# Attention block on one core: f32r products for the turned maxima, softmax denominators moved behind the last values of a half

## The chip, the core and the metric

The kernel runs on one core of a Trainium2 chip. The metric is the device time of one execution in microseconds (us). PE is the matrix engine, PEld its weight loads, DVE the vector engine, ACT the scalar engine, POOL GpSimd, and SP the engine that issues most loads and stores.

## What is computed

One transformer block for 4 sequences of 1024 tokens of width 512, with an adaptive norm ahead of the attention (16 heads of 32) and ahead of a mixture of 16 experts (2 for each token). Cut to what the change touches:

```
qkv = h @ W_qkv.T;  q, k, v = split(qkv);  q, k = rope(q), rope(k)
att = where(causal, q @ k.T / sqrt(32), -inf)
y   = softmax(att) @ v
out = y @ W_o.T
```

## The kernel before, in words

**Stages.** The attention of all sequences comes first, then the routing and the experts. The change touches only the attention.

**Groups, steps and pairs.** Heads are worked on four at a time: 4 sequences x 4 groups of heads are 16 groups `i`. A group has 24 steps `n`, and `step = 24 * i + n`. In each step the scores of one pair are made: 128 keys (`kt`) by up to 512 queries (`qc`) for two heads (`hp`), in two banks of PSUM (`score_columns`, lines 533 and 538; 538 adds the mask to a diagonal block by an f32r product of the mask with the identity). ACT takes their exponential (line 684) into one of four `probs` buffers. Each even step PE adds the products of the last two steps with the values (`values`, line 556). Steps 0 to 7 are the first half of a group (queries 0 to 511), steps 8 to 23 the second half.

**Denominators.** The exponentials are summed over keys into `prob_sum`, the even steps by POOL (line 1130), the odd ones by DVE (line 940). When a half is done, `denominators` (line 568) sums over the 128 partitions by four products with ones, ACT takes logarithm and exponential of the negative (lines 751 and 757), and DVE scales the output (`scale_output`, line 874). ACT copies the unscaled output out of its bank in `take_output` (line 745). The table `TAKE` says at which step a half's output is taken: one step after its last pair, steps 8 and 24. `DEN` is one step later.

**Maxima.** The shift of each softmax is found a group ahead: `score_rows` (line 505) makes scores query by query, two blocks a step, and DVE takes their maxima (lines 844 and 847). For each half, `parts_of_shift` puts them into `max_tok` as a high part rounded to f32r (line 863) and the rest (line 866). `turn_max` (line 515) transposes four tiles of `max_tok` to rows, and ACT writes these rows below the queries (`rows_of_max`, line 738), so that the scores of the next group come out shifted. Halves are combined at steps 9 and 25 and turned a step later.

**Projection.** In 8 steps of each group `project` (line 483) makes q, k and v of 128 tokens of the next group; ACT copies the values (line 717), DVE and POOL rotate q and k (lines 912, 917 and 1144), PE turns them two steps later (`turn`, line 492), ACT and DVE split them in parts (lines 727 and 898) and SP moves them by way of DRAM into `stack_t`. In the last group of a sequence the output projection of the one before (line 580) and the norms of the next come in between (line 891 makes the low part of a norm, line 882 its statistics, line 1138 scales the output weights on POOL).

**What sets the order.** Each engine runs one loop over the steps and does, in a fixed order of `if step in TABLE` lines, what the tables name. Nothing reorders this. PSUM has a ring of 7 banks: `uses_of` lists all uses of a step in PE's order, `place_uses` gives each the bank handed out longest ago, and `bank_free` makes PE wait until the use before it has been read.

PE's loop over a step, as far as it matters:

```
if 0 <= step < STEPS * GROUPS: score_columns(step)
if step in SCORE: score_rows(..., SCORE[step][1])
if step in NORM_C: first_norm(...)
if step in TURN: turn(...)
if step in MAX_TURN: turn_max(...)
if step in DEN: denominators(...)
...
if ... step % 2 == 0: values(step - 1)
if step in SCORE: score_rows(..., SCORE[step][1] + 1)
if step in PROJECT: project(...)
```

Of the kernel before, what the change touches and what calls it, by code (L numbers as in the profile page):

```python
# [19 lines left out]
P = 128  # L20
NT = L // P
TT = B * NT
C = D // P
HG = 4
# [5 lines left out]
MROW = 3 * DH  # L30
# [29 lines left out]
TURN = {step + 2: it for step, it in PROJECT.items()}  # L60
# [7 lines left out]
TAKE = {STEPS * i + n + 1: (i, qc) for i in range(GROUPS) for n, qc in CHUNK_END.items()}  # L68
DEN = {step + 1: iq for step, iq in TAKE.items()}
SECOND = {second_step(b, t): (b, t) for b in range(B) for t in range(NT)}  # L70
# [39 lines left out]
def uses_of(step):  # L110
    uses = [("columns", 2 * step), ("columns", 2 * step + 1)] if 0 <= step < STEPS * GROUPS else []
    if step in SCORE:
        uses.append(("max", NM * SCORE[step][0] + SCORE[step][1]))
    for kind, table in (("norm", NORM_C), ("turn", TURN), ("max_turn", MAX_TURN), ("den", DEN), ("out", OUT_FROM),
                        ("second_t", SECOND_T), ("logits", SECOND_L)):
        if step in table:
            major, minor = table[step]
            uses.append((kind, (2 if kind in ("max_turn", "den") else NT) * major + minor))
    if step in SCORE:
        uses.append(("max", NM * SCORE[step][0] + SCORE[step][1] + 1))  # L120
    if step in PROJECT:
        uses.append(("project", NT * PROJECT[step][0] + PROJECT[step][1]))
    return uses
# [20 lines left out]
BANK, BEFORE = place_uses()  # L144
# [6 lines left out]
def adaln_block(nc, x, w_qkv_t, w_o_t, wg_t, bal, w1, w2, c_t, w_mod, ident, mask, rope, k_ones,  # L151
# [13 lines left out]
    with ctx:  # L165
# [47 lines left out]
        with ExitStack() as part:  # L213
            def sb(name, shape, dt=f32):
                return part.enter_context(nc.sbuf_tensor(name, shape, dt))
# [32 lines left out]
            neg_all = sb("neg_all", [P, NT // 2, HG])  # L248
            max_tok = sb("max_tok", [P, NT // 2, MROW + 2 * HG])
            c_sb = sb("c_sb", [P, C, B])  # L250
# [68 lines left out]
            with nc.Block() as block:  # L319
# [112 lines left out]
                def _(pe):  # L432
# [77 lines left out]
                    def turn_max(i, half):  # L510
                        use = ("max_turn", 2 * i + half)
                        pe.wait_ge(parts_of_max, 2 * (2 * i + half + 1))
                        bank_free(use)
                        for t in range(NT // 2):
                            mm = nc.tensor.transpose(ring[0:MROW + 2 * HG, BANK[use], t * P:t * P + P],
                                                     max_tok[:, t, :], ident_f[:, :])
                        mm.then_inc(max_ps, 1)
# [117 lines left out]
                    for step in TIMELINE:  # L635
# [15 lines left out]
                        if step in MAX_TURN:  # L651
                            turn_max(*MAX_TURN[step])
                        if step in DEN:
                            denominators(*DEN[step])
                        if step in HALF_OUT:
# [8 lines left out]
                        if 0 <= step - 1 < STEPS * GROUPS and step % 2 == 0:  # L664
                            values(step - 1)
                        if step in SCORE:
                            score_rows(SCORE[step][0], SCORE[step][1] + 1)
# [4 lines left out]
                def _(act):  # L672
# [122 lines left out]
                    for step in TIMELINE:  # L795
# [21 lines left out]
                        if step in TAKE:  # L817
                            take_output(*TAKE[step])
                        if step in DEN:
                            logarithm(*DEN[step])  # L820
                            reciprocal(*DEN[step])
                        if step in PROJECT:
# [7 lines left out]
                def _(dve):  # L830
# [20 lines left out]
                    def parts_of_shift(i, half):  # L851
                        u = 2 * i + half
                        neg = neg_all[:, :, :] if half else neg_max[:, 0, :, :]
                        dve.wait_ge(s_max, NM * i + HALF_MAXES[half])
                        if half:
                            if i:
                                dve.wait_ge(parts_of_max, 4 * i)
                            nc.vector.tensor_tensor(neg, neg_max[:, 1, :, :], neg_max[:, 2, :, :], ALU.min)\
                                .then_inc(neg_all_ready, 1)
                            dve.wait_ge(neg_all_ready, i + 1)  # L860
                        if u:
                            dve.wait_ge(max_ps, u)
                        nc.vector.tensor_copy(max_tok[:, :, MROW:MROW + 2 * HG:2].bitcast(f32r), neg)\
                            .then_inc(parts_of_max, 1)
                        dve.wait_ge(parts_of_max, 2 * u + 1)
                        nc.vector.tensor_tensor(max_tok[:, :, MROW + 1:MROW + 2 * HG:2], neg,
                                                max_tok[:, :, MROW:MROW + 2 * HG:2], ALU.subtract).then_inc(parts_of_max, 1)

# [162 lines left out]

                    nc.vector.memset(max_tok[:, :, :], 0.0)
                    nc.vector.memset(c_wide[:, :, B:P // C], 0.0)
# [14 lines left out]
                    for step in TIMELINE:  # L1048
# [30 lines left out]
                        if step in SCORE:  # L1079
                            maximum(SCORE[step][0], SCORE[step][1] + 1)  # L1080
                        if step in DEN:
                            scale_output(*DEN[step])
                        if step in PROJECT:
# [602 lines left out]
```

## Time and profile before

| | |
|---|---|
| median of three runs | 1687.25 us (1685.73 to 1687.4) |
| the profiled execution | 1683.36 us |
| its span, first to last instruction | 1681.6 us |
| granted PE clock, mean over the span | 0.94 |
| busy in the span: PE, DVE, ACT, POOL | 1437.2, 1244.7, 835.3, 759.4 us |

In the profile a row of the timeline is one instruction, or several alike in one row with their count (x4). Busy time of PE is modelled, since matmuls are pipelined: a row's duration reaches beyond the start of the next. An f32 matmul counts as two instructions (x8 for four products), a transpose as one. Names stand as written<-read, and what stands in brackets behind a row is the time for which its engine was idle before it and what ended that.

### The profile page before, as it was taken

Reading aid. Unit: us, or ns where it says so; the run is one execution under the profiler, and the core shown is the slowest. Engines: PE = TensorE matmul, PEld = TensorE weight load, DVE = VectorE, ACT = ScalarE, POOL = GpSimd, SP = SyncE. Lnnn points to the kernel's source line nnn. Section 1 sums busy time; section 2 is a strip of 40 time slices with the busy share of each in tenths; the row PEclk is TensorE's granted clock in tenths of the full one; section 3 lists DMA queues with packets and bytes.
Section 4 is the critical chain, followed back from the end, with each engine's and each line's share of the span. In section 5 each row is a group of like instructions: output and inputs, shape, how many; then the busy total and the mean of one; then the engine's idle time right before and its main releaser. Section 6 shows DMA issues by size and latency. Waiting matters only on the chain. (4 is left out here: it accounts for less than half of the span.)

```text
span 1681.6 us, 27971 instructions
## 1 busy us (share of the span) xinstructions
PE 1437.2 (85%) x8739; PEld 1052.8 (63%) x8739; DVE 1244.7 (74%) x2931; ACT 835.3 (50%) x1418; POOL 759.4 (45%) x677
## 2 busy tenths in 40 slices
PE   5679998899999879999988999999873999999900
PEld 3557675566567655757666666775341999999800
DVE  3577777687777768777777777778758777777787
ACT  4324547534354654345466434555423666666522
POOL 2245445342434535233544433354525677777500
PEclk9899999999999989999999999999995999999955
DMA  6544443544344353424446342434644554444399
GB/s 215 176 147 150 132 144 89 163 120 151 101 132 133 100 163 113 157 84 130 119 115 179 114 151 88 120 95 148 228 161 163 163 182 156 148 143 144 119 348 382
DMA packets 128530, 255.07 MB, mean 152 GB/s; under 512 B 15633, under 2 KB 67345, under 8 KB 127905
## 3 DMA queue, kind: packets, MB, share of 16 engines
q1 hardware_dynamic: 104192, 184.46, 35.5%
q0 software_dynamic: 13952, 48.25, 8.5%
q10 hardware_dynamic: 10272, 20.97, 3.5%
q8 instruction: 57, 0.93, 0.2%
q14 instruction: 57, 0.46, 0.1%
HBM read 167.60 MB, written 86.02 MB: 151 GB/s over the span
## 5 line engine op out<-in xcount | busy, mean ns | idle before, releaser
L684 ACT ACTIVATE probs<-ring 128x1024 f32<-128x1024 f32 (+3 forms) x384 | 310.2, 811 | 197.4 <-PE ring L538 126.6
L505 PE MATMUL ring<-stack_t 96*128 96x512 f32 (+3 forms) x768 | 290.3, 402 | 19.1 <-DMA stack_t<-stack_dram 11.6
L1144 POOL TENSOR_TENSOR rope_a<-rope_a,rope_b 128x256 f32<-128x256 f32 x128 | 127.7, 998 | 347.2 <-DVE rope_b L917 340.2
L483 PE MATMUL ring<-w_parts,h_hi 128*128 128x384 f32 x1024 | 275.5, 351 | 9.3 <-DVE neg_max L847 4.0
L847 DVE CUSTOM_DVE_ANT_0 ring<-ring,later_b 128x384 f32<-128x384 f32 (+3 forms) x512 | 247.1, 496 | 23.1 <-PE ring L505 21.7
L533 PE MATMUL ring<-stack_t 128*128 128x512 f32 (+3 forms) x768 | 241.8, 372 | 22.0 <-ACT probs L684 12.1
L505 PEld LDWEIGHTS ring<-stack_t 96*128 96x128 f32 x768 | 142.1, 193 | 169.9 <-issue 69.2
L1130 POOL TENSOR_TENSOR prob_sum<-prob_sum,probs 128x1024 f32<-128x1024 f32 (+3 forms) x128 | 229.0, 1789 | 24.1 <-ACT probs L684 23.1
L483 PEld LDWEIGHTS ring<-w_parts,h_hi 128*128 128x128 f32 x1024 | 191.4, 197 | 17.4 <-issue 12.1
L844 DVE TENSOR_REDUCE neg_max<-ring 128x1 f32<-128x512 f32 x256 | 174.8, 683 | 11.8 <-PE ring L505 11.8
L483 PE MATMUL ring<-w_parts,h_lo 128*128 128x384 f32 x512 | 177.5, 347 | 0.0
L533 PEld LDWEIGHTS ring<-stack_t 128*128 128x128 f32 x768 | 141.1, 192 | 49.9 <-issue 17.8
L556 PE MATMUL y_ps<-probs,side 128*32 128x512 f32 (+3 forms) x1536 | 167.2, 508 | 2.3 <-ACT probs L684 2.3
L912 DVE TENSOR_TENSOR rope_a<-ring,trig 128x256 f32<-128x256 f32 x128 | 54.2, 424 | 146.7 <-ACT side L717 146.5
L1497 PE MATMUL up_ps<-xg_t,w_now 128*128 128x128 f32 x1280 | 157.7, 277 | 0.0
L1497 PEld LDWEIGHTS up_ps<-xg_t,w_now 128*128 128x128 f32 x1280 | 151.0, 194 | 0.1
L1558 DVE TENSOR_TENSOR w_lo<-w_sb,w_hi 128x1024 fp32r<-128x1024 f32 x80 | 98.3, 1228 | 60.8 <-ACT w_hi L1532 44.3
L717 ACT COPY side<-ring 128x128 f32<-128x128 f32 x128 | 33.7, 263 | 211.0 <-PE ring L483 210.6
L1456 POOL DMA_INDIRECT xg<-h_dram,rows_of x80 | 116.1, 1451 | 29.4 <-issue 23.8
L940 DVE TENSOR_TENSOR prob_sum<-prob_sum,probs 128x1024 f32<-128x1024 f32 (+3 forms) x128 | 124.8, 975 | 0.0
L1465 POOL DMA_INDIRECT y_dram<-side,rows_of x80 | 92.9, 1162 | 62.8 <-DVE side L1568 57.7
L580 PE MATMUL ring<-w_out,y_t 128*128 128x512 f32 x256 | 116.0, 595 | 5.9 <-DVE y_t L874 5.9
(191 smaller groups left out, 2551.0 us busy)
## 6 DMA issues: line engine op xcount, KB each, us to landing
stack_t<-stack_dram SPq DMA_DIRECT2D x384, 128.0 KB, 3.3
stack_dram<-parts SPq DMA_DIRECT2D x64, 512.0 KB, 2.7
w_parts<-w_dram SPq DMA_DIRECT2D x24, 768.0 KB, 7.1
w_sb<-y_dram SPq DMA_DIRECT2D x32, 512.0 KB, 8.4
w_sb<-w SPq DMA_DIRECT2D x22, 512.0 KB, 5.7
x_in<-x SPq DMA_DIRECT2D x32, 256.0 KB, 3.7
x<-x SPq DMA_DIRECT2D x32, 256.0 KB, 3.6
x_dram<-x SPq DMA_DIRECT2D x32, 256.0 KB, 2.9
```

Of the source, the lines that this page charges most:

```text
L483: mm = nc.tensor.matmul(ring[:, BANK[use], 0:384], lhs[:, c, cols], rhs[:, c, :], start=(k == 0), stop=(k == len(products) - 1))
L505: nc.tensor.matmul(ring[:, BANK[use], 0:width], stack_t[0:MROW, i % 2, 0, h, qt * P:qt * P + P], stack_t[0:MROW, i % 2, 1, h, kc * 512:kc ...
L533: mm = nc.tensor.matmul(ring[:, bank, q0:QC], stack_t[:, i % 2, 1, h, kt * P:kt * P + P], stack_t[:, i % 2, 0, h, qc * QC + q0:(qc + 1) * QC],
L556: mm = nc.tensor.matmul(y_ps[DH * h:DH * h + DH, q0:QC], v_tok[:, i % 2, kt, h, :], probs[:, (step - 1 + h // 2) % PROBS, h % 2, q0:QC], s ...
L684: nc.scalar.activation(probs[:, step % PROBS, :, q0:QC], ring[:, bank:bank + 2, q0:QC], ACT.Exp)\
L844: nc.vector.tensor_reduce(neg_max[:, which, t, h:h + 1], ring[:, BANK[use], 0:width], AX.X, ALU.max, negate=True).then_inc(s_max, 1)
L847: nc.vector.tensor_tensor_reduce(ring[:, BANK[use], 0:width], ring[:, BANK[use], 0:width], later_b[:, QC - width:QC], -1.0, 3e38, ALU.add, ...
L940: nc.vector.tensor_tensor(total[:, :, q0:QC], then[:, :, q0:QC], now[:, :, q0:QC], ALU.add)\
L1130: nc.gpsimd.tensor_tensor(total[:, :, q0:QC], then[:, :, q0:QC], now[:, :, q0:QC], ALU.add)\
L1144: nc.gpsimd.tensor_tensor(rope_a[:, t % 2, :], rope_a[:, t % 2, :], rope_b[:, :], ALU.add)\
L1456: pool.indirect_dma_start(out=xg[:, s % 4, :], out_offset=None, in_=h2_dram, in_offset=bass.IndirectOffsetOnAxis(ap=rows_of[:, 1, s:s + 1] ...
L1497: mm = nc.tensor.matmul(up_ps[:, j, f * P:f * P + P], w1_now[:, j, c, f * P:f * P + P], xg_t[:, j, c, :], start=(c == 0), stop=(c == C - 1))
```

## The change

Two edits:

1. `turn_max` multiplies the tiles of `max_tok` with the identity as f32r products, instead of f32 transposes. For that `max_tok` is f32r, and the low part is rounded where DVE writes it; the subtraction reads the high part as f32, and `max_tok` is zeroed as u32.
2. `DEN` is gone: denominators, logarithm, reciprocal and scaling belong to the step in `TAKE`, one earlier. On PE they stand behind `values`, ahead of the second `score_rows` and `project`. On ACT logarithm and reciprocal follow `take_output` directly. On DVE `scale_output` stands behind the step's second maximum. In `uses_of` the denominators' bank is handed out in the new order, and so later uses get other banks: the banks of 733 of 1984 uses change.

```diff
-DEN = {step + 1: iq for step, iq in TAKE.items()}
...
-    for kind, table in (("norm", NORM_C), ("turn", TURN), ("max_turn", MAX_TURN), ("den", DEN), ("out", OUT_FROM),
-                        ("second_t", SECOND_T), ("logits", SECOND_L)):
+    for kind, table in (("norm", NORM_C), ("turn", TURN), ("max_turn", MAX_TURN), ("out", OUT_FROM),
+                        ("second_t", SECOND_T), ("logits", SECOND_L), ("den", TAKE)):
...
-            max_tok = sb("max_tok", [P, NT // 2, MROW + 2 * HG])
+            max_tok = sb("max_tok", [P, NT // 2, MROW + 2 * HG], f32r)
...
-                            mm = nc.tensor.transpose(ring[0:MROW + 2 * HG, BANK[use], t * P:t * P + P],
-                                                     max_tok[:, t, :], ident_f[:, :])
+                            mm = nc.tensor.matmul(ring[0:MROW + 2 * HG, BANK[use], t * P:t * P + P],
+                                                  max_tok[:, t, :], ident_r[:, :], start=True, stop=True)
...
-                        if step in DEN:
-                            denominators(*DEN[step])
                         if step in HALF_OUT:
...
                             values(step - 1)
+                        if step in TAKE:
+                            denominators(*TAKE[step])
                         if step in SCORE:
...
                             take_output(*TAKE[step])
-                        if step in DEN:
-                            logarithm(*DEN[step])
-                            reciprocal(*DEN[step])
+                            logarithm(*TAKE[step])
+                            reciprocal(*TAKE[step])
...
-                        nc.vector.tensor_copy(max_tok[:, :, MROW:MROW + 2 * HG:2].bitcast(f32r), neg)\
+                        nc.vector.tensor_copy(max_tok[:, :, MROW:MROW + 2 * HG:2], neg)\
                             .then_inc(parts_of_max, 1)
...
-                                                max_tok[:, :, MROW:MROW + 2 * HG:2], ALU.subtract).then_inc(parts_of_max, 1)
+                                                max_tok[:, :, MROW:MROW + 2 * HG:2].bitcast(f32), ALU.subtract).then_inc(parts_of_max, 1)
...
-                    nc.vector.memset(max_tok[:, :, :], 0.0)
+                    nc.vector.memset(max_tok[:, :, :].bitcast(u32), 0)
...
-                        if step in DEN:
-                            scale_output(*DEN[step])
+                        if step in TAKE:
+                            scale_output(*TAKE[step])
```

The order on PE at the end of a first half, before (the group whose denominators start at 792.16; y_ps is the bank of the values, `prob_sum,ones` are the denominators, `w_parts` the projection):

```order
L556 MATMUL y_ps<-probs,side 32x128 x4
L505 MATMUL ring<-stack_t 128x512
L483 MATMUL ring<-w_parts,h_hi 128x384 x2
...
L483 MATMUL ring<-w_parts,h_lo 128x384
L533 MATMUL ring<-stack_t 128x512 x2
L505 MATMUL ring<-stack_t 128x512
L568 MATMUL ring<-prob_sum,ones 32x512 x4
L505 MATMUL ring<-stack_t 128x128
L533 MATMUL ring<-stack_t 128x512 x2
L505 MATMUL ring<-stack_t 128x512
L492 MATMUL ring<-ident_r,rope_a 128x128 x2
L515 MATMUL ring<-ident_r,max_tok 104x128 x4
```

and in the changed kernel, where a line number is one lower:

```order
L555 MATMUL y_ps<-probs,side 32x128 x4
L567 MATMUL ring<-prob_sum,ones 32x512 x4
L504 MATMUL ring<-stack_t 128x512
L482 MATMUL ring<-w_parts,h_hi 128x384 x2
...
L482 MATMUL ring<-w_parts,h_lo 128x384
L532 MATMUL ring<-stack_t 128x512 x2
L504 MATMUL ring<-stack_t 128x512
L504 MATMUL ring<-stack_t 128x128
L532 MATMUL ring<-stack_t 128x512 x2
L504 MATMUL ring<-stack_t 128x512
L491 MATMUL ring<-ident_r,rope_a 128x128 x2
L514 MATMUL ring<-ident_r,max_tok 104x128 x4
```

The denominators moved from behind the projection and the next step's scores to ahead of them; the turn of the rotated heads and of the maxima stayed.

The order on DVE at the end of a second half, before (`y_t<-y_t,ring` is the scaling; `max_tok` the parts of the maxima):

```order
L847 ISA ring,neg_max<-ring,later_b 128x512
L847 ISA neg_max 128x1
L847 ISA ring,neg_max<-ring,later_b 128x128
L847 ISA neg_max 128x1
L858 TENSOR_TENSOR neg_all<-neg_max 128x16
L863 CAST max_tok<-neg_all 128x4x4
L866 TENSOR_TENSOR max_tok<-neg_all,max_tok 128x4x4
L898 TENSOR_TENSOR parts<-ring,parts 128x2x128
L847 ISA ring,neg_max<-ring,later_b 128x128
L847 ISA neg_max 128x1
L874 TENSOR_TENSOR y_t<-y_t,ring 128x512
```

and in the changed kernel, where a line number is two lower:

```order
L845 ISA ring,neg_max<-ring,later_b 128x512
L845 ISA neg_max 128x1
L872 TENSOR_TENSOR y_t<-y_t,ring 128x512
L845 ISA ring,neg_max<-ring,later_b 128x128
L845 ISA neg_max 128x1
L856 TENSOR_TENSOR neg_all<-neg_max 128x16
L861 CAST max_tok<-neg_all 128x4x4
L864 TENSOR_TENSOR max_tok<-neg_all,max_tok 128x4x4
L896 TENSOR_TENSOR parts<-ring,parts 128x2x128
L845 ISA ring,neg_max<-ring,later_b 128x128
L845 ISA neg_max 128x1
```

The scaling moved from behind the parts of the maxima to ahead of them. In a first half it moved from behind a step's last maximum to behind that of the step before, ahead of the rotation.

## Rows read from the trace of the kernel before

**Rows 1.** Window: its us, busy us (count) of PE, PEld, DVE, ACT, POOL; clock, DMA
```profile
130.00:1240.00 1110.00, 1031.49 (x6114) 701.49 (x6114) 835.83 (x2205) 559.05 (x933) 484.55 (x427) 0.98 0.44 133
```
**Rows 2.** Groups by form, PE, the turned maxima (busy us, mean ns, idle before)
```profile
L515 PE MATMUL ring<-ident_r,max_tok 128*104 128x128 f32 x128 | 20.1, 280 | 7.7 <-DVE max_tok L866 4.8 <-DVE h_lo L891 3.0
```
**Rows 3.** Timeline of PE, f32r products of 128 columns (start us, us, engine)
```profile
614.93 0.22 PE L533 MATMUL ring<-stack_t 128*128 128x128 f32 x1
614.99 0.27 PE L538 MATMUL ring<-ident_r,mask_r 128*128 128x128 f32 x1
615.10 0.27 PE L533 MATMUL ring<-stack_t 128*128 128x128 f32 x1
```
**Rows 4.** Timeline around the end of a first half
```profile
788.91 0.50 PE L505 MATMUL ring<-stack_t 96*128 96x512 f32 x1
789.00 0.42 DVE L940 TENSOR_TENSOR prob_sum<-prob_sum,probs 128x256 f32<-128x256 f32 x1
...
791.57 0.27 ACT L717 COPY side<-ring 128x128 f32<-128x128 f32 x1 [1.63 <-PE ring L483]
...
792.16 1.07 PE L568 MATMUL ring<-prob_sum,ones 128*32 128x512 f32 x8
...
793.16 0.33 PE L505 MATMUL ring<-stack_t 96*128 96x128 f32 x1
...
793.55 0.18 DVE L866 TENSOR_TENSOR max_tok<-neg_max,max_tok 128x16 f32<-128x16 f32 x1
...
794.30 0.60 PE L515 MATMUL ring<-ident_r,max_tok 128*104 128x128 f32 x4
```
**Rows 5.** Timeline around the end of a second half
```profile
829.01 0.41 DVE L940 TENSOR_TENSOR prob_sum<-prob_sum,probs 128x256 f32<-128x256 f32 x1
829.15 0.50 PE L505 MATMUL ring<-stack_t 96*128 96x512 f32 x1
...
830.55 0.33 DVE L847 CUSTOM_DVE_ANT_0 ring<-ring,later_b 128x128 f32<-128x128 f32 x1
830.57 1.06 PE L568 MATMUL ring<-prob_sum,ones 128*32 128x512 f32 x8
...
831.22 0.18 DVE L866 TENSOR_TENSOR max_tok<-neg_all,max_tok 128x16 f32<-128x16 f32 x1
...
832.42 0.61 PE L515 MATMUL ring<-ident_r,max_tok 128*104 128x128 f32 x4
...
833.00 0.69 DVE L874 TENSOR_TENSOR y_t<-y_t,ring 128x512 f32<-128x512 f32 x1 [0.67 <-ACT ring L757]
```
**Rows 6.** Timeline around the end of a first half with a norm
```profile
546.41 0.50 PE L505 MATMUL ring<-stack_t 96*128 96x512 f32 x1
...
547.41 0.42 DVE L940 TENSOR_TENSOR prob_sum<-prob_sum,probs 128x256 f32<-128x256 f32 x1
...
552.62 0.69 DVE L891 TENSOR_TENSOR h_lo<-ring,h_hi 128x512 fp32r<-128x512 f32 x1 [1.15 <-ACT h_hi L710]
...
555.00 0.33 PE L505 MATMUL ring<-stack_t 96*128 96x128 f32 x1
```
**Rows 7.** Timeline, a subtraction on DVE beside POOL's scaling of weights
```profile
632.65 2.35 POOL L1138 TENSOR_TENSOR w_out<-w_out,x 128x1024 f32<-128x1024 f32 x1
632.76 2.27 DVE L866 TENSOR_TENSOR max_tok<-neg_max,max_tok 128x16 f32<-128x16 f32 x1
...
635.09 0.64 PE L515 MATMUL ring<-ident_r,max_tok 128*104 128x128 f32 x4 [1.42 <-DVE max_tok L866]
```
**Rows 8.** Timeline around the end of a second half with logits
```profile
688.93 0.18 DVE L866 TENSOR_TENSOR max_tok<-neg_all,max_tok 128x16 f32<-128x16 f32 x1
...
690.98 0.39 PE L515 MATMUL ring<-ident_r,max_tok 128*104 128x128 f32 x2
```
**Rows 9.** Timeline, the output projection behind a turn
```profile
720.84 3.70 PE L580 MATMUL ring<-w_out,y_t 128*128 128x512 f32 x8 [1.24 <-DVE y_t L874]
```
**Rows 10.** Timeline, DVE behind a change of sequence
```profile
617.30 0.69 DVE L882 BATCH_NORM_STATS2 stats<-x_in 128x6 f32<-128x512 f32 x1 [4.68 <-DMA x_in<-x]
```

## The prediction

> **What bounds the kernel now.** I read the busy time by stretch first, then the timeline around four denominators, then the groups by form. In the attention part, from 130 to 1240 us, PE is busy 1031 of 1110 us and its clock stands at full speed nearly throughout [rows 1]; DVE has 836 us of work, ACT 559, POOL 485. So PE sets the pace, its queue is in order, and what decides is each place at which PE reaches an instruction before its input is there. The whole effect of this change lies in that stretch: 32 denominators and 32 turns of maxima, one of each per half of a group.
>
> **The turned maxima.** 128 transposes of 104x128, with f32 operands [rows 2], become 128 f32r matmuls. Four of them take 0.60 us, the last of them its own 0.27, so one starts each 0.11 us [rows 2, 4]. The trace has no f32r matmul with 104 weights. The nearest are 128x128 ones with a fresh weight load each: where two follow each other so, they start 0.11 us apart [rows 3], no better than the transposes. The other bound is the 0.06 us from one start to the next where the load was already done (614.93 to 614.99, [rows 3]); 4 x 0.05 x 32 is 6.4 us. I take 1.3 us, 0.04 a turn, since every one of the four loads its own weights, and keep 0 and 6.4 as ends. (The Trainium skill, "TensorE: Matmul & The Clock Gate", section on LDWEIGHTS, has a load last as long as its columns at 1.2 GHz: 104 columns would be 87 ns, an estimate of 22 ns less each and 2.8 us in all.) The low part is now rounded where it is written, by the same instruction of 16 elements (0.18 us, [rows 5]): nothing. The zeroing at the start is one instruction either way.
>
> **The denominators of a first half.** They stood behind the projection and the next step's scores; now they stand right behind the last values. They read sums that DVE makes, and DVE is behind PE there. PE is free at 788.91, the sum runs from 789.00 to 789.42 [rows 4], so with 0.06 for the semaphore (as from 635.03 to 635.09, [rows 7]) the denominators start at 789.48: PE stands 0.57 us. They hold PE for 1.00 us (792.16 to 793.16, [rows 4]), and the projection behind them comes 1.57 us later. Nothing is lost yet by those 1.00 us, since they are gone from the next step. But the projection feeds ACT's copy (791.57), then the rotation and a maximum on DVE, then the parts of the maxima, which DVE finishes at 793.73; PE turned them at 794.30. The denominators were the cover of that chain. Without it the parts are there at 795.30, and PE turns them at 795.36: **1.06 us late**. ACT's copy, logarithm and reciprocal move ahead of the next exponential, but wait for less than the projection takes, and DVE's scaling fits in its wait for the projection: both cost nothing. Such a place occurs 6 times (denominators at 136.82, 195.73, 491.11, 792.16, 1088.61 and 1147.16): 6.4 us.
>
> Three first halves (250, 546, 847 us) have the norm of the next batch in them. There the sum is done at 547.83, 1.42 after PE is free at 546.41 [rows 6], so with the semaphore PE stands 1.49 us; the low part of the norm follows the projection by way of ACT and moves from 552.62 by 2.45 us, to an end at 555.77, and a row of scores that now takes that bank can start at 555.83 instead of 555.00. That is 0.85 each, 2.6 us. Three more (at 335, 635, 931 us) have DVE's subtraction held for 2.27 us while POOL works on the output weights, and PE waits 1.42 [rows 7]. The sum is early there, so only the 1.00 counts; both chains hang on the rotation and move together, so the collision stays: 3 x 1.0 = 3.0 us. Three (419, 719, 1015 us) stand before an output projection which waited 1.24 us [rows 9], because its bank had been the denominators'. In the new placement its bank was a row of scores'. The turn comes 0.5 us later, but the 1.24 goes: 3 x -0.75 = -2.2 us. The sixteenth first half waits for a slow sum both times: 0.
>
> **The denominators of a second half.** PE is free at 829.15, the sum is done at 829.42 [rows 5], the denominators start at 829.48, 0.33 late. The larger cost is on DVE: scaling now stands ahead of the row and of the parts of the maxima, not behind them. It starts 2.43 us after the denominators do (830.57 to 833.00, [rows 5]), which is 831.91, and holds DVE 0.61 until the next. From that row (830.55) to the subtraction (831.22) it took 0.67, and 0.18 for the subtraction. So the parts are ready at 833.37 and PE turns them at 833.43 instead of 832.42: **1.0 us late**, the 0.33 being inside it. 8 places, 8.0 us. With logits in between (390, 688, 985 us) PE reached the turn 1.87 us after the parts were there [rows 8], and only the wait for the sum stays: 3 x 0.4 = 1.2 us. The three at the change of batch (302, 599, 899 us) shift by 1.0 too, but a few steps on DVE waits 4.68 us for a load of x [rows 10]. SP issues it from its own queue, before the delayed work, so I take its landing not to move: 0. The last batch's gives 0.6, the very last 0.
>
> **The sum**: 6.4 + 2.6 + 3.0 - 2.2 + 8.0 + 1.2 + 0.6 = 19.6; less 1.3 is **18.3 us slower**. The profiled execution took 1683.4 us and would become 1701.7; it lies 0.2% under the median of the three runs, 1687.25, so for a median I say **1705**. A measurement of this kernel tells some 0.2%, 3.4 us, from no change. Behind each place I carry the delay on, since every engine's next work hangs on PE's there. If a third is made up in PE's 78 us of waits and the turns give 6.4, it is 1687.25 + 13.1 - 6.4 = 1694; if the four places that I cost at 0 to 0.6 cost 1.0 each, the turns give nothing, and two ties come on top, 1715.
>
> **Rivals.**
> (a) Faster, 0.12. DVE ends the parts of the maxima before PE gets to the turn, and the waits that stand there now go. They are 3.0 us behind the low part of a norm, whose bank the turn took, and 4.8 behind the parts themselves [rows 2], and 1.24 at each of three output projections [rows 9]: with 6.4 from the turns 3.0 + 4.8 + 3.7 + 6.4 = 17.9, 1669.3 us. For it: the old norm bank and output bank are indeed given up. Against: the parts had 0.57 us in hand in a first half and 1.02 in a second, and are to come 1.57 and 1.97 later. It decides from the point where that hand is the larger.
> (b) No change to 5 us slower, 0.12, 1687 to 1692. The order moves, but PE's 78 us of waits take the delay up. Against: in the stretches at 788 and 829 PE has next to none for ten steps.
> (c) Dearer, 0.08, some 1719. The long ties of DVE and POOL as at 632.76 [rows 7] come about at new places, 2.1 us each (2.27 less 0.18); seven of them are 14.7, and 1705 + 14 is 1719. Longer standing may also let the clock fall.
> (d) Faster by the clock, 0.02. The granted clock is 0.98 over the part [rows 1], which is 22 of 1110 us; had the transposed turns brought that about, all of it back would be 1665. Against: the turns in [rows 4] run at the 2.4 GHz level, 0.11 us each, and are 20 of the 1031 us of PE [rows 2]. (The Trainium skill, "TensorE: Matmul & The Clock Gate", Part 4, says that transposes do not count as a busy PE for the clock. By that rule turning them into matmuls helps, and the transposes of x, h and the rotated heads stay what they are. No row shows it.)
> That the change doesn't do what it says is the low end of its first part: f32r turns no cheaper, 1.3 us more in all.
>
> **The numbers.** Forecast 0.66, all slower. (a) and (d) are faster, 0.14; (b) is within 0.2% with 0.08 and slower with 0.04; (c) 0.08 slower. Together 0.14 faster, 0.08 same, 0.78 slower. The forecast's own range is 1694 to 1716. Taking in (b) and most of (c), the range is 1686 to 1718: it leaves (a) and (d) out below and a tail above.
>
> **What will show it.** Right: in the profile of the changed kernel PE stands 0.3 to 0.6 us before most denominators, behind DVE's sum; PE stands 0.5 to 1 us before most turns of maxima, or the column scores just ahead of them, behind DVE's parts, scaling or rotation; the 1.24 us at three output projections are gone; the four turns start 0.09 to 0.11 us apart. PE's busy time in the attention part stays within 7 us, and its idle time grows by about 20. Wrong: if DVE's sums land before PE gets there, if the parts of the maxima are done before the turn, or if the delay of one place cannot be found ten steps on.

## The result and the profile after

The changed kernel took **1705.42 us** (median of 4 runs, 1700.56 to 1709.98) against 1687.06 (1685.73 to 1687.4) beside it: ratio **1.0122**, 95% interval 1.01 to 1.0145, so 17 to 24 us slower; the two medians alone are 18.4 us apart. A later comparison on another chip (e11 below) gave 1.0137 (1.0117 to 1.0156). The profiled execution is the slowest of the four, 1709.98 us with a span of 1708.2; it stands 26.6 us over the span before.

The first stretch to look at is the one of [rows 1], here as PE's windows of the changed kernel (columns as there):

```profile
130.00:1240.00 1110.00, 1014.83 (x5979) 698.61 (x5979) 817.21 (x2186) 553.79 (x918) 475.92 (x420) 0.97 0.43 127
```

In the same 1110 us PE did 135 instructions fewer, since each step comes later (the span is longer and the window is not). Over the whole span PE is busy 1442.6 us, 5.4 more than before, and idle 265.6, 21.2 more. PE lost its time standing. Which waits grew is in the groups of the changed kernel, by form (busy us, mean ns of one, idle before and what ended it):

```profile
L567 PE MATMUL ring<-prob_sum,ones 128*32 128x512 f32 x256 | 37.2, 651 | 20.5 <-issue 20.5
L514 PE MATMUL ring<-ident_r,max_tok 128*104 128x128 f32 x128 | 19.6, 279 | 5.6 <-DVE max_tok L864 5.6
```

and in its list of waits (us, times, longest):

```profile
PE ring L567 <- issue: 20.5, 27, 4.9
...
PE ring L532 <- ACT probs L683: 21.4, 31, 1.7
...
PE ring L532 <- DVE rope_b L915: 11.6, 23, 0.6
...
PE ring L532 <- DVE y_t L872: 4.8, 8, 0.6
```

PE now stands 20.5 us ahead of the denominators, 27 times; before it was 4.2, once. "Issue" here means that the wait hides its releaser: PE waits for two semaphores of the sums, and the row of DVE's sum shows which. Ahead of the turns [rows 2] only the long ties with POOL are left, and one wait of 0.96 in the last group. The standing there has moved one instruction forward, to the column scores, which wait for the rotation 23 times (11 before) and 8 times for the scaling. They also wait longer for ACT's exponentials. Before the change that was

```profile
PE ring L533 <- ACT probs L684: 12.1, 18, 1.7
```

None of these 9.3 us lies in a tight place, as I call the six first halves and eight second halves that have no norm, collision (of DVE with POOL, [rows 7]), logits, output projection or change of batch in them. The largest of them are at the norms (0.47 each), at the collisions (0.91 each, without effect: from the projection to the turn it takes 6.6 us before and after) and at the changes of batch, see below.

**A first half**, the place of [rows 4], in the timeline of the changed kernel:

```profile
805.96 0.42 DVE L938 TENSOR_TENSOR prob_sum<-prob_sum,probs 128x256 f32<-128x256 f32 x1
...
806.48 1.06 PE L567 MATMUL ring<-prob_sum,ones 128*32 128x512 f32 x8 [0.53 <-issue]
...
807.47 0.50 PE L504 MATMUL ring<-stack_t 96*128 96x512 f32 x1
...
810.09 0.27 ACT L716 COPY side<-ring 128x128 f32<-128x128 f32 x1 [1.30 <-PE ring L482]
...
810.73 0.48 DVE L915 TENSOR_TENSOR rope_b<-ring,trig 128x128 f32<-128x128 f32 x2
...
811.36 0.70 PE L532 MATMUL ring<-stack_t 128*128 128x512 f32 x2 [0.55 <-DVE rope_b L915]
...
812.09 0.18 DVE L864 TENSOR_TENSOR max_tok<-neg_max,max_tok 128x16 fp32r<-128x16 f32 x1
...
812.32 0.59 PE L514 MATMUL ring<-ident_r,max_tok 128*104 128x128 f32 x4
```

Lay both places on DVE's sum (789.00 and 805.96, 16.96 apart). The low part comes at 793.55 before and 795.13 now, 1.58 later; the turn at 794.30 and 795.36, 1.06 later. PE no longer stands at the turn but 1 us earlier, at the second column scores, which have the projection's bank and wait for the rotation. Both ends of the chain fall together: without that wait, by these rows, the turn would have stood about 0.5 us for the parts.

**A second half**, the place of [rows 5]:

```profile
847.02 0.41 DVE L938 TENSOR_TENSOR prob_sum<-prob_sum,probs 128x256 f32<-128x256 f32 x1
...
847.53 1.06 PE L567 MATMUL ring<-prob_sum,ones 128*32 128x512 f32 x8 [0.31 <-issue]
...
849.27 0.58 ACT L756 ACTIVATE ring<-ring 128x512 f32<-128x512 f32 x1
...
849.95 0.69 DVE L872 TENSOR_TENSOR y_t<-y_t,ring 128x512 f32<-128x512 f32 x1
...
850.69 0.45 PE L532 MATMUL ring<-stack_t 128*128 128x384 f32 x1 [0.60 <-DVE y_t L872]
...
851.18 0.18 DVE L864 TENSOR_TENSOR max_tok<-neg_all,max_tok 128x16 fp32r<-128x16 f32 x1
...
851.43 0.56 PE L514 MATMUL ring<-ident_r,max_tok 128*104 128x128 f32 x4
```

On the sum (18.01 apart) scaling stands at 831.94, the parts are done at 833.35 and the turn at 833.42, 1.00 later than before. Here the column scores hold the denominators' old bank and wait for the scaling, 0.60.

**The output projection** of [rows 9] has no wait any more, as at 429.81 and the two later ones:

```profile
429.81 3.65 PE L579 MATMUL ring<-w_out,y_t 128*128 128x512 f32 x8
```

To price each place I took the start of the column scores of the step three later, changed less before, less the same at the place's own step: six tight first halves 1.05 to 1.16, eight second halves 0.93 to 0.97, three with logits 0.29 to 0.33, three ahead of an output projection -1.10, the second half before the very last 0.58 and the sixteenth first half 0.60. The others vary from profile to profile: three with a norm 2.5, 2.6 and 0.6, three with the collision 2.5, 0.1 and 2.4. The changes of batch cost 2.3, 2.3 and 3.8 and give back 4.2, 1.9 and 2.0 behind. There PE waits for an exponential that ACT takes only after logarithm and reciprocal, three times 1.56 us where it was 0.46 (the first line is of the kernel before, the others of the changed one):

```profile
304.02 0.41 PE L533 MATMUL ring<-stack_t 128*128 128x384 f32 x1 [0.46 <-ACT probs L684]
...
310.70 0.60 ACT L750 ACTIVATE ring<-ring 128x512 f32<-128x512 f32 x1
311.33 0.58 ACT L756 ACTIVATE ring<-ring 128x512 f32<-128x512 f32 x1
311.83 1.02 ACT L683 ACTIVATE probs<-ring 128x1024 f32<-128x1024 f32 x1
...
312.99 0.41 PE L532 MATMUL ring<-stack_t 128*128 128x384 f32 x1 [1.56 <-ACT probs L683]
```

### The profile page after: what moved, and what is told of

Its sections match the earlier page's. It is cut to its first block and busy times, and to the rows that moved or that the text cites. A ratio compares the mean times of both kernels' runs of the same rounds, so it can differ in the third digit from the quotient of the medians.

```text
span 1708.2 us, 27971 instructions
## 1 busy us (share of the span) xinstructions
PE 1442.6 (84%) x8739; PEld 1061.0 (62%) x8739; DVE 1243.4 (73%) x2931; ACT 837.6 (49%) x1418; POOL 761.7 (45%) x677
## 5 line engine op out<-in xcount | busy, mean ns | idle before, releaser
L504 PE MATMUL ring<-stack_t 96*128 96x512 f32 (+3 forms) x768 | 286.8, 400 | 14.7 <-DMA stack_t<-stack_dram 12.1
L482 PE MATMUL ring<-w_parts,h_hi 128*128 128x384 f32 x1024 | 279.1, 355 | 9.4 <-DVE neg_max L842 3.9
L482 PEld LDWEIGHTS ring<-w_parts,h_hi 128*128 128x128 f32 x1024 | 195.7, 201 | 16.2 <-issue 12.8
L555 PE MATMUL y_ps<-probs,side 128*32 128x512 f32 (+3 forms) x1536 | 171.0, 518 | 1.8 <-ACT probs L683 1.8
L1454 POOL DMA_INDIRECT xg<-h_dram,rows_of x80 | 116.9, 1462 | 29.5 <-issue 23.8
L537 PE MATMUL ring<-ident_r,mask_r 128*128 128x128 f32 x512 | 118.4, 238 | 0.0
```

What stands on the lines that cost most here:

```text
L482: mm = nc.tensor.matmul(ring[:, BANK[use], 0:384], lhs[:, c, cols], rhs[:, c, :], start=(k == 0), stop=(k == len(products) - 1))
L504: nc.tensor.matmul(ring[:, BANK[use], 0:width], stack_t[0:MROW, i % 2, 0, h, qt * P:qt * P + P], stack_t[0:MROW, i % 2, 1, h, kc * 512:kc ...
L537: mm = nc.tensor.matmul(ring[:, bank, q0:q0 + P], mask_r[:, :], ident_r[:, :], start=False, stop=True)
L555: mm = nc.tensor.matmul(y_ps[DH * h:DH * h + DH, q0:QC], v_tok[:, i % 2, kt, h, :], probs[:, (step - 1 + h // 2) % PROBS, h % 2, q0:QC], s ...
```

## The experiments

The theory under test: the denominators used to cover, on PE, a chain that starts ahead of them (projection or next scores, ACT, rotation or maxima on DVE, parts of the maxima), and each half costs what that chain now comes later. Rivals: the turns, ACT's order, the wait for the sum itself, the banks. All ratios are against the kernel before, beside it on the same chip. Each run has one profile, and its place prices are from that one.

**e1, the turns alone** (`max_tok` as f32r and the four products of the diff, nothing moved).

> The kernel before, with the maxima turned by f32r products and nothing moved. Theory (the move is the loss, the turns give 0.04 us each): 1.2 us faster than before, 1685 to 1687 us; the turn's first start to the next product 0.50 to 0.51 us instead of 0.54, the three waits of 1.42 us at the turn stay. Rival (turns as cheap as streaming allows): 5 to 6 us faster. Rival (the rounded low part or its f32r write holds DVE or PE): slower than before by 3 us or more.

1684.72 us, ratio 1.0007 (0.9991 to 1.0022); the span is 0.7 us shorter, each tight place 0.05 to 0.14, 0.10 in the mean. The starts of the four products of a turn are 0.09 us apart in a second half, and from the first of them to the next product it takes 0.460 us instead of 0.544. In a first half the first pair is 0.14 apart and the four take 0.507 instead of 0.529, but the first starts 0.08 sooner behind the product before it. So a turn gives 0.08 to 0.10 us here, not the 0.04 of the prediction, and 32 of them about 3 us (estimate). The total does not show it: its interval allows 1.5 us of gain at most. A second half, the first line of the kernel before (the turn there is at 832.42, [rows 5]), the others of e1:

```profile
832.97 1.07 PE L556 MATMUL y_ps<-probs,side 128*32 128x512 f32 x8
...
829.18 0.53 PE L515 MATMUL ring<-ident_r,max_tok 128*104 128x128 f32 x4
829.64 1.07 PE L556 MATMUL y_ps<-probs,side 128*32 128x512 f32 x8
```

**e2, the move alone** (the diff without its f32r lines).

> The changed kernel with the old f32 transposes and the old max_tok: the move of the denominators alone. Theory: all of the loss is here, so 1 to 2 us above the changed kernel, 1705 to 1709 us, and PE stands 0.31 us before most denominators of a second half and 0.53 to 0.55 before those of a first. Rival (the f32r turns are part of the loss): clearly below the changed kernel, 1695 us or less.

1705.39 us, 1.0127 (1.0104 to 1.0149). The whole loss is in the move.

**e3b, the scaling behind the parts again**, one step later behind `parts_of_shift`, and the bank of the denominators passed on three uses later:

```diff
-                        if step in TAKE:
-                            scale_output(*TAKE[step])
+                        if step - 1 in TAKE:
+                            scale_output(*TAKE[step - 1])
-        handed[bank[use]] = k
+        handed[bank[use]] = k + (3 if use[0] == "den" else 0)
```

> The changed kernel with DVE's scaling put one step later, behind the parts of the maxima, and with the denominators' bank left unused for three more uses, so that neither the turn nor the column scores ahead of it can wait for the scaling. PE's order is that of the change. Theory: a second half then costs only the wait for DVE's sum, 0.33 instead of 0.95 us, at 8 to 11 places, and a first half stays at 1.05: 5 to 8 us below the changed kernel, 1697 to 1701 us. Rival (the delay of a second half comes from ACT, whose logarithm and reciprocal now stand ahead of the next exponential): no gain, 1703 to 1708 us.

1730.83 us, 1.0289 (1.0266 to 1.0311): both statements missed; first halves cost 2.6 to 3.9 us, second halves 1.10 to 1.16. In nine first halves the bank still goes to the column scores two steps on, which now wait for a scaling that comes after the parts:

```profile
820.85 0.73 PE L533 MATMUL ring<-stack_t 128*128 128x512 f32 x2 [2.09 <-DVE y_t L873]
```

In second halves it goes to a row of scores two steps on. The scaling now stands behind the parts, at 862.17, but PE waits 0.84 in all eight places for ACT's exponential, which stands behind logarithm and reciprocal:

```profile
861.38 1.02 ACT L684 ACTIVATE probs<-ring 128x1024 f32<-128x1024 f32 x1
...
862.17 0.68 DVE L873 TENSOR_TENSOR y_t<-y_t,ring 128x512 f32<-128x512 f32 x1
...
862.55 0.41 PE L533 MATMUL ring<-stack_t 128*128 128x384 f32 x1 [0.84 <-ACT probs L684]
```

So putting DVE's order right gives nothing back: the path over ACT that the rival named ends within 0.2 us of the one over the scaling. That both totals missed comes from the first halves, where the run shows that the scaling can hold PE through the bank.

**e4b, as e3b, and the denominators at the end of PE's step**, behind the projection, their bank handed out there; on ACT the copy of the values of the new projection ahead of logarithm and reciprocal.

> As the one before, and on PE the denominators stand at the end of their step, behind the second row and the projection, with ACT's copy of the values ahead of logarithm and reciprocal. Theory (a first half loses 1.05 us because the projection and its chain to the turn come 1.0 us later, and because DVE's sum is not there): the projection is no longer late and the sum is in, so nearly all is back: 1683 to 1690 us, no PE wait at the denominators, the turn of a first half 0 to 0.3 us late. Rival (what counts is that the denominators no longer cover the rotation between projection and turn, wherever they stand ahead of the turn's step): still 1 us a first half, 1695 us or more.

1705.24 us, 1.0143 (1.0118 to 1.0168). The expected gain failed, the rival's bound held. PE waits for the sum only once here, in the sixteenth first half, and second halves still cost 1.15 to 1.22, first halves 1.4 to 1.5 in four places of six. The denominators, asked for before the next column scores, hold these and their exponential back by their own 1.0 us. Scores of two steps on that have a bank of the column scores just before, as those of most second halves had in the kernel before too, now find it still in use:

```profile
803.86 0.50 PE L507 MATMUL ring<-stack_t 96*128 96x512 f32 x1 [0.77 <-ACT probs L686]
...
843.34 0.42 PE L535 MATMUL ring<-stack_t 128*128 128x384 f32 x1 [1.09 <-ACT probs L686]
```

The first of them stands in a first half, the second in a second one, where the parts had been done for over half a microsecond.

**e5 to e7, one kind of place at a time.** `DEN` is back for all other halves, on PE, ACT, DVE and in `uses_of`:

```diff
+NEAR = {step: (i, qc) for step, (i, qc) in TAKE.items() if qc}
+DEN = {step + 1: iq for step, iq in TAKE.items() if step not in NEAR}
```

with the conditions `qc` (e5), `not qc and step + 2 not in SECOND` (e6) and `not qc and step + 2 in SECOND` (e7).

> The changed kernel, but only the denominators of second halves are moved; those of first halves stay where they were, on PE, ACT and DVE. Places from the changed kernel's trace: eight tight second halves at 0.95 and three with logits at 0.31 are 8.5 us, the last 0.6, the changes of sequence given back, the f32r turns -1.2: 8 us, ratio 1.005. Theory (each half pays for itself, through the chain that the denominators covered): 1.004 to 1.006, about half of the loss, and second halves cost 0.95 each as before. Rival (the halves cost each other, through the bank table or a clock that falls more often): second halves cost under 0.5 or over 1.5 each, or this run and the next do not add up to the whole loss of 1.012.

> The changed kernel, but only the denominators of the 13 first halves that have no output projection two steps on are moved. Places from the changed kernel's trace: six tight ones at 1.07 are 6.4, with the norm 2.5, 2.5 and 0.6, with the collision 2.4, 2.4 and 0.1, the last 0.6: 17.5 less 1.2 for the f32r turns is 16 us, of which some 3 are slower clock behind the places at 255 and 562: ratio 1.008 to 1.010. Rival (no sum of places): the tight first halves cost less than 0.8 or more than 1.4 here.

> The changed kernel, but only the three denominators that stand two steps ahead of an output projection are moved. Theory (the gain there is real and has nothing to do with the other places): -1.1 us at each, and another -1.2 behind two of them: 3.3 to 5.7 us faster, less 1.2 more for the f32r turns: ratio 0.996 to 0.998, the best kernel so far. Rival (the gain was only delay carried in, which those stretches gave back): the three places change by less than 0.3 and the ratio is 0.999 to 1.001.

e5: 1691.42 us, 1.0039 (1.0023 to 1.0055), the low end of what was expected; second halves 1.07 to 1.25 against e1, with 0.4 less behind three. e6: 1706.97 us, 1.0150 (1.0121 to 1.0179), above its range; tight first halves 1.16 to 1.28 as before, two of the three collisions 2.3 and 4.0. e7: 1681.05 us, 0.9988 (0.9975 to 1.0), a little less gain than expected, -1.11 at each of the three places; of the further 1.2 behind two of them 1.0 shows behind one. Of each take the 0.0007 of e1 away: 0.0032 + 0.0143 - 0.0019 + 0.0007 = 0.0163 for the whole, against 1.0122 to 1.0137 measured; the intervals overlap. First halves carry most of the loss. They do so by their odd places (norm and collision), not by the tight ones, which are 6.5 us.

**e8, the bank of the output projection alone**: nothing moved, f32r turns, and

```diff
-        handed[bank[use]] = k
+        handed[bank[use]] = k + (2 if use[0] == "den" and use[1] in (8, 16, 24) else 0)
```

> The kernel before with f32r turns and no denominators moved; in the bank table the bank of the denominators is held two uses longer at those three places, so that the output projection takes the bank of a row of scores and the transposes behind it take the denominators'. Theory (all the gain at those places is the bank): the 1.24 us wait of the output projection is gone or under 0.3, the place is 0.8 to 1.3 faster and the ratio is that of the run before, 0.996 to 0.999. Rival (the gain needs the move, since PE then has the turn's wait instead, or the transposes now wait for the scaling): the place gains under 0.3.

1682.74 us, 0.9992 (0.9979 to 1.0006); each of the three places 0.53 to 0.55 faster, between the two statements. The wait for the scaling is gone and another stands there, for a maximum on DVE that comes just ahead of it:

```profile
419.00 3.27 PE L581 MATMUL ring<-w_out,y_t 128*128 128x512 f32 x7 [0.80 <-DVE neg_max L848]
```

Half the gain at these places is this bank. The other half is no matter of the scaling, which stands behind that maximum on DVE: here the output projection got the bank of the second row of scores of the step before, in the changed kernel, by its table, that of the first row, whose maximum DVE takes over 2 us sooner. No run gives it the first row's bank with nothing moved.

**e9, the denominators one place later**, behind the row that follows the last values, still ahead of the projection.

> The changed kernel with the denominators one place later on PE: behind the row of scores that follows the last values, still ahead of the projection (and in the bank table the same). Theory (a first half costs what its chain project, rotation, parts is held back; a second half costs what scaling holds back on DVE): in first halves the 0.5 us row covers most of the 0.53 wait for the sum, so the projection comes some 0.4 earlier and a tight first half costs 0.6 to 0.7 instead of 1.07 (1.17 against the f32r kernel); in tight second halves the denominators start as before (sum done at 1.72 against the row's end at 1.75), so they stay at 0.9 to 1.05 though PE no longer waits for the sum. Ratio 1.0127 less 12 x 0.4 of 1683 = 1.009 to 1.011. Rival (the price is PE's wait for the sum, wherever it stands): second halves fall by 0.3 as well, to 0.65, and with logits to 0.

The ratio missed: 1.0139 (1.0122 to 1.0157) against 1.009 to 1.011 expected. The five runs lie wide apart, 1695.70 to 1714.94, and the profiled one is the lowest, so what follows rests on the place prices. PE's wait for the sum is 0.11 in a tight first half and nothing in a second one (timeline, a first half and then a second one):

```profile
795.67 1.06 PE L569 MATMUL ring<-prob_sum,ones 128*32 128x512 f32 x8
...
836.52 1.07 PE L569 MATMUL ring<-prob_sum,ones 128*32 128x512 f32 x8
...
839.79 0.42 PE L534 MATMUL ring<-stack_t 128*128 128x384 f32 x1 [0.95 <-DVE y_t L874]
...
840.50 0.53 PE L516 MATMUL ring<-ident_r,max_tok 128*104 128x128 f32 x4
```

Against e1 second halves cost 1.09 to 1.17 (1.02 to 1.05 in the changed kernel): the 0.31 is gone ahead of the denominators and stands, whole, ahead of the column scores, 0.95 instead of 0.60. The rival that the wait for the sum is the price falls. Tight first halves cost 0.91 to 1.03 instead of 1.16 to 1.26, some 0.24 less and not 0.4: the row that no longer precedes the projection takes 0.24 of PE there, not its 0.50.

**e10, e7 and two more banks**: at three steps the bank of the norm is passed on 3 uses later and that of the denominators 2.

> The kernel with only the three denominators ahead of output projections moved (e7), and at the three norms at a change of batch the banks of the norm and of the denominators held longer in the table, so that the turn of maxima takes a row's bank and the column scores behind it take those two. Theory (that 1.07 us wait before the turn is the bank's alone): the wait goes, the column scores wait 0.2 to 0.6 for the scaling instead, so 0.3 to 1.0 at each of three places: ratio to e7 0.9982 to 0.9995, to the kernel before 0.997 to 0.998. Rival (the next step waits for the low part of the norm or for the parts anyway): the same as e7 within 0.0005, the wait shows one or two steps on.

1682.95 us, **0.9985** (0.9975 to 0.9995), from e7 not to be told apart. The wait before the turn [rows 6] that I meant to remove is still there, and longer:

```profile
554.41 0.55 PE L518 MATMUL ring<-ident_r,max_tok 128*104 128x128 f32 x4 [1.34 <-DVE neg_max L853]
```

The turn now has a row's bank, whose maximum DVE takes only behind the low part of the norm. The rival holds, and these three places are 0.16 to 0.28 dearer than in e7.

**e11, the changed kernel again.**

> The changed kernel itself, once more and on the chip of these runs, with another profile: theory, ratio 1.011 to 1.014 as first measured, the tight places as in the first profile within 0.05 us; the places with norm and collision (2.5 there, where the clock fell behind two of them) differ from profile to profile by up to 1.5. Rival (the first profile was an outlier): tight places off by over 0.2, or a ratio under 1.009.

1708.73 us, 1.0137 (1.0117 to 1.0156). Tight first halves 1.07 to 1.13, second halves 0.93 to 0.96, output -1.10: the same within 0.05. The norms cost 0.98, 1.01 and 2.02 here, the collisions 2.5, 2.4 and 2.1.

## Why the prediction came out right

The time came out within the range, for the reason named: work that was the cover of a chain on ACT and DVE was moved ahead of it, and most of what the chain lost in cover came back as a wait. That the median is met to within half a microsecond is luck: four runs lie between 1700.56 and 1709.98, and e11 found 1708.73, 23.8 us over the kernel before. Several terms were mis-sized, the lower clock was in none, and one path, over ACT, was put at nothing.

Point by point, the changed kernel's prices against the terms of the sum. The prices have the gain of the f32r turns in them, which the sum takes off at its end; in e2, which has the move alone, the six tight first halves are 6.9 us and the eight second halves 8.1.

- **First halves, 1.06 each**: 6.5 us in six places for 6.4. The instants fit, once 16.96 is taken off: the parts were to be there at 795.30 and PE to turn at 795.36; they were done at 795.31 and turned at 795.36. That the chain from the projection is what holds PE is shown by e9, where it is over 0.23 sooner and the price falls as much. What the prediction did not have is that PE waits for it at the column scores.
- **Second halves, 1.0 each**: 7.6 for 8.0. Scaling was to start at 831.91 and the turn at 833.43; 831.94 and 833.42 came, with 18.01 taken off. What the prediction did not have are two more paths: the column scores wait for the same scaling through their bank, and end at the same time; and by e3b and e4b, with DVE's order mended, ACT's exponential costs as much (1.10 to 1.22). So the scaling ahead of the parts is what PE waits for here, but not the only thing that would make it wait.
- **With logits 0.4**: 0.9 us for 1.2. **The last batch's**: 0.58 for 0.6. **The sixteenth first half, 0**: 0.60, and 0.90 in e11.
- **f32r turns, 1.3**: mis-sized. A turn gives 0.08 to 0.10 in e1, about 3 us in all, and 0.07 in the changed kernel against e2 at the tight places, about 2.
- **With a norm, 0.85**: right where the clock stays up. In e11, from the sum to the row of scores that takes the norm's bank,

```profile
559.23 0.42 DVE L938 TENSOR_TENSOR prob_sum<-prob_sum,probs 128x256 f32<-128x256 f32 x1
...
567.71 0.33 PE L504 MATMUL ring<-stack_t 96*128 96x128 f32 x1 [0.19 <-DVE h_lo L889]
```

  it is 8.48 us, and 7.59 in [rows 6]: 0.89 later. But in the first profile the same place cost 2.6. The denominators there, and the window of 3.4 us from their start:

```profile
562.45 1.93 PE L567 MATMUL ring<-prob_sum,ones 128*32 128x512 f32 x8 [1.45 <-issue]
...
562.50:565.90 3.40, 3.40 (x13) 1.64 (x14) 1.27 (x5) 2.45 (x4) 0.03 (x1) 0.50 0.14 46
```

  The clock is at 0.50, the 1.2 GHz level, and the eight products take 1.93 us instead of 1.07. PE had stood for 1.45 us just before, as predicted (1.49); that the clock falls behind it was in no term.
- **With the collision, 1.0**: mis-sized, 2.1 to 2.5 in five of six. One step that failed is "the sum is early there". It is, as long as PE is at the lower clock there, as it was in the profile before and is at two places of e11, where the values take 0.66 us. In the first profile after, PE ran the values at full clock, 0.43, came early and stood:

```profile
333.39 0.43 PE L555 MATMUL y_ps<-probs,side 128*32 128x128 f32 x8
...
334.80 0.42 DVE L938 TENSOR_TENSOR prob_sum<-prob_sum,probs 128x256 f32<-128x256 f32 x1
335.32 1.06 PE L567 MATMUL ring<-prob_sum,ones 128*32 128x512 f32 x8 [1.50 <-issue]
...
343.29 0.58 PE L514 MATMUL ring<-ident_r,max_tok 128*104 128x128 f32 x4 [1.54 <-DVE max_tok L864]
343.81 1.75 PE L555 MATMUL y_ps<-probs,side 128*32 128x512 f32 x8
```

  The collision itself stayed, as said (1.54 for 1.42), and behind it the clock falls: 1.75 us for eight products that take 1.06 elsewhere. In e11 the sum is early at this place and the turn comes 1.2 us late, near the 1.0 of the sum; the other 1.3 comes behind the turn, where PE is at the lower clock too:

```profile
342.15 1.94 PE L555 MATMUL y_ps<-probs,side 128*32 128x512 f32 x8
...
341.20:344.50 3.30, 3.23 (x14) 1.45 (x15) 1.16 (x5) 1.86 (x1) 2.30 (x1) 0.50 0.38 158
```

  The same clock behind the same turn makes up 1.2 to 1.3 us at the other two collisions of e11. In the kernel before it stayed up behind all three (1.07 for the eight products). So the second step that failed is that only the move itself was counted.
- **Ahead of the output, -0.75**: mis-sized the other way, -1.10, and another -1.2 behind two of them. The turn came 0.37 us later and not 0.5, and the projection follows 0.42 behind its start instead of 1.83. By e8 half of the gain is that the bank is no longer the denominators'; the rest goes with which row's bank came in its place.
- **Change of batch, 0**: nearly, but not by the path named. 2.3 to 3.8 us of delay, not the 1.0 of the other second halves, all but 0.2 of it in sum given back a few steps on. The prediction put ACT's logarithm and reciprocal ahead of the exponential at no cost. Here they cost: PE's wait for the exponential grows from 0.46 to 1.56.

In the first profile the places add up to 23 us against 18.3, without the sixteenth first half: norm and collision 5 dearer, the output 1.1 cheaper. The rest of the 26.6 lies outside them. From 130 to 1230 us the stretches with the granted clock at its lower level add up to 72 us there, 61 in e11, 44 in e1 and 42 before. The 30 us more in the first profile are worth 15 us at most (an estimate: half of them, if PE works throughout), the 20 more of e11 10. So the clock may be a large part of the loss: e9's profiled run has 44 us at the lower level and is 12.3 us longer than the one before, while its other four runs, at a mean clock of 0.932 to 0.933 instead of 0.938, take 11 to 19 us more. Rival (c) named the clock without a price. No run here holds the clock, so its share is not shown apart from the standing. Rival (a) fell because the parts do come later than the time in hand; (b) because little takes the delay up: behind most tight places it is there to 0.05 us until the next place. The 0.4 that goes behind three second halves is no delay made up, since e7, which moves no second half, has it too; 0.25 goes behind the first second half and 0.75 behind the last tight first half. For (d), e1 made the turned transposes matmuls and got no clock back (44 us at the lower level for 42).

The Trainium skill ("TensorE: Matmul & The Clock Gate", section on LDWEIGHTS) has a load last as long as its columns at 1.2 GHz, an estimate of 87 ns for 104. The starts of a turn in e1, 0.09 us apart, agree with it. By that rule 2.8 us would go in all, and the tight places of e1 make it about 3; the 1.3 of the sum was the poorer figure.

## What to carry to other kernels

Work on the busiest engine that waits for nothing can be the cover of a chain that starts before it. Before moving it earlier, put the chain's end beside the instruction that needs it and see what time is in hand; what exceeds it comes back as a wait. A wait taken away at one instruction shows up at the next, behind the same engine (e9, e8 and e10) or behind another that was nearly as late (ACT in e3b), and a shared ring of banks gives every late reader a second way to hold the producer. And where the queues are nearly tied, move only the places that gain: three of thirty-two here, for a ratio of 0.9988, whose interval (0.9975 to 1.0) ends at no gain. A sum of full-clock terms leaves out what more standing does to the clock, which here can be as large as several of the terms.

## What was not expected of the hardware

Standings of PE of 1.45 us were followed by 3.4 us at the 1.2 GHz level in two of three equal places of one profile, and in one of three in another; the same program pays a microsecond and a half or nothing. A subtraction of 16 elements a partition on DVE takes 2.28 us instead of 0.18 when POOL scales weights beside it, at a new time too, so the tie is the program's and not chance.
